# Column sums from high and low parts on TensorE, a rebuilt head and two banded last tiles in a fused conditioned-FFN kernel

**Profiler page.** The page is one execution under the profiler, slowest core; times in us unless marked ns, Lnnn a source line. Parts: engine busy times, 40 slices in busy tenths (PEclk is TensorE's granted clock), DMA queues, the critical chain, the costliest instruction groups (busy, mean ns, idle before and its releaser), DMA issues.

```text
span 182.3 us, 3428 instructions
## 1 busy us (share of the span) xinstructions
PE 175.9 (96%) x1248; PEld 171.4 (94%) x1248; DVE 111.9 (61%) x388; ACT 84.9 (47%) x182; POOL 95.5 (52%) x81
## 2 busy tenths in 40 slices
PE   7899979999999999999999999999999999999993
PEld 6487979999999999999999999999999999999992
DVE  2588967777555565665555656655556656655583
ACT  3855675774334543543345534543355445432400
POOL 8595654555444455554444455554444555546550
PEclk9999999999999999999999999999999999999999
DMA  6991004344333343443333434443334434221113
GB/s 172 362 328 74 18 14 131 116 129 135 99 102 93 112 129 120 129 131 117 94 99 97 129 124 124 129 129 100 102 80 126 133 117 129 76 72 58 58 61 115
DMA packets 18896, 21.26 MB, mean 117 GB/s; under 512 B 9272, under 2 KB 10168, under 8 KB 18880
## 3 DMA queue, kind: packets, MB, share of 16 engines
q1 hardware_dynamic: 10384, 18.91, 32.2%
q10 hardware_dynamic: 8496, 2.14, 5.5%
HBM read 10.82 MB, written 8.39 MB: 105 GB/s over the span
## 4 chain that ended last, share of the span: by engine, by line
PE 92%; ACT 4%; DVE 1%; ACTq 1%; issue 0%; POOL 0%; POOLq 0%
PE ps_o L592 56%; PE ps_y L577 15%; PE ps_o L603 12%; PE ps_o L658 2%; PE ps_o L539 1%; PE ps_o L533 1%; PE ps_o L565 1%; ACT L339 1%; ACTq L314 1%; ACT y_hi L292 1%; PE ps_o L618 1%; PE ps_o L573 1%; ACT mixm L196 1%; PE ps_o L664 0%; PE ps_y L547 0%
## 5 line engine op out<-in xcount | busy, mean ns | idle before, releaser
L255 POOL TENSOR_TENSOR xs<-xs,ab_row 128x512 f32<-128x512 f32 x32 | 40.9, 1279 | 71.4 <-ACT ab_row L301 70.0
L592 PE MATMUL ps_o<-proj_hi,y_hi 128*128 128x324 f32 x240 | 58.0, 323 | 0.0
L592 PE MATMUL ps_o<-proj_lo,y_hi 128*128 128x324 f32 x240 | 55.1, 310 | 0.0
L592 PE MATMUL ps_o<-proj_hi,y_lo 128*128 128x324 f32 x240 | 55.0, 310 | 0.0
L258 POOL TENSOR_TENSOR xs<-xs,b_base 128x512 f32<-128x512 f32 x32 | 41.7, 1303 | 4.6
L592 PEld LDWEIGHTS ps_o<-proj_hi,y_lo 128*128 128x128 f32 x240 | 40.2, 188 | 0.0
L483 DVE TENSOR_TENSOR xs<-ps_o,xs 128x512 f32<-128x512 f32 x30 | 20.7, 691 | 31.5 <-PE ps_o L603 31.5
L301 ACT ACTIVATE ab_row<-csum,abias 128x512 f32<-128x512 f32 x32 | 23.2, 726 | 35.5 <-issue 35.4
L592 PEld LDWEIGHTS ps_o<-proj_lo,y_hi 128*128 128x128 f32 x240 | 39.7, 189 | 0.0
L592 PEld LDWEIGHTS ps_o<-proj_hi,y_hi 128*128 128x128 f32 x240 | 39.3, 189 | 0.0
L292 ACT CAST y_hi<-ps_y 128x512 fp32r<-128x512 f32 x31 | 18.2, 587 | 44.9 <-PE ps_y L577 44.8
(11 more groups left out here) (99 smaller groups left out, 167.0 us busy)
## 6 DMA issues: line engine op xcount, KB each, us to landing
xs<-x_in_dram SPq DMA_DIRECT2D x32, 256.0 KB, 3.0
out_dram<-xs SPq DMA_DIRECT2D x30, 256.0 KB, 2.0
proj_raw<-proj_dram SPq DMA_DIRECT2D x4, 388.0 KB, 4.2
gT_parts<-g_parts ACTq DMA_TRANSPOSE x28, 2.3
lb_raw<-lora_b_dram SPq DMA_DIRECT2D x1, 256.0 KB, 5.6
b_base<-b_row_dram SPq DMA_DIRECT2D x1, 256.0 KB, 6.5
cond_sb<-cond_dram SPq DMA_DIRECT2D x1, 205.0 KB, 2.6
out_dram<-xs ACTq DMA_DIRECT2D x2, 81.0 KB, 1.8
```

The costliest lines, as they stand in the source:

```text
L255: nc.gpsimd.tensor_tensor(xs[:, t, :], xs[:, t, :], ab_row[:, t % 2, :], ALU.add).then_inc(x_ab_done, 1)
L592: mm = nc.tensor.matmul(ps_half(t, h), a[:, t % 2, c, :], b[:, c, h, :], start=(m < 2), stop=(m >= 6 * C - 2), skip_group_check=True)
```

**Old kernel.**

- time, median of 3 runs: 184.4 us (184.36 to 184.43)
- the profiled execution's own time: 184.21 us
- its span: 182.3 us
- TensorE matmul busy: 175.9 us (96%)
- VectorE, ScalarE, GpSimd busy: 111.9, 84.9, 95.5 us
- share of the chain that ended last: TensorE 92%, ScalarE 4%, VectorE 1%
- granted TensorE clock in all 40 slices: 9 (90% or more)

**Reference program.**

```python
# 128 samples, 32 channels, 512 features; 8 kernels of the conditioned layer; 8 experts of rank 16
h = gelu(cond_128 @ W0 + b0); h = gelu(h @ W1 + b1)
att = softmax(h @ W2 + b2)                               # [128, 8]
agg_w = einsum('bk,koi->boi', att, weight)               # a 32x32 mix of channels for each sample
agg_b = att @ bias_k
y = einsum('boi,bih->boh', agg_w, x) + agg_b[:, :, None]
base = y @ W_base.T + b_base
w = sparsemax(y @ W_router.T + b_router)                 # [.., 8]
h = einsum('bsd,edr->bser', y, lora_A)
expert = einsum('bser,bse,ero->bso', h, w, lora_B)
out = x + base + expert                                  # [128, 32, 512], float32
```

**Patch.** The condition weights come in twelve copies (three column groups, four terms of 8 rows each), and VectorE makes the high and low parts of them and of the attention weights, so that an aggregation is one fp32r matmul over 32 rows. GpSimd's sums of the four weight chunks are gone: TensorE multiplies a matrix of ones by the high and the low part of each chunk, 16 fp32r matmuls that accumulate in PSUM, placed at four points of the head. GpSimd makes the low parts of chunks 1, 2 and 3 (before: only 2), and the router biases first for 8 tiles, then for the rest. ScalarE starts tile 0's `g` before its copies for late tiles. Both last tiles are now computed in bands, one after the other, and are stored in one and three pieces (before: two and three).

```diff
-    K = wk.shape[0]
+    TERMS, GROUPS = 4, 3
+    ROWS = CH * GROUPS
+    K = CH // TERMS
+    assert wk.shape[0] == ROWS
...
-        ps_mid_last, ps_outer_last = ps_out(LAST)[:, 0, 0:HALF], ps_out(LAST)[:, 1, 0:HALF]
-        ps_small_last = ps_mid_last[:, SIDE:SIDE + 2 * SMALL].rearrange("p (h n) -> p h n", h=2)
-        ps_mid_base = ps_out(LAST)[:, 0, 0:2 * (HALF - SIDE)].rearrange("p (h n) -> p h n", h=2)[:, :, 0:SIDE]
-        ps_outer_base = ps_outer_last.rearrange("p (h n) -> p h n", h=2)
-        ps_gT_last = ps_y_all[:, LAST % 2, 256:256 + P]
-        ps_scratch_last = ps_out(LAST)[:, 0, :]
+        def ps_mid(t):
+            return ps_out(t)[:, 0, 0:HALF]
+        def ps_outer(t):
+            return ps_out(t)[:, 1, 0:HALF]
+        def ps_mid_small(t):
+            return ps_mid(t)[:, SIDE:SIDE + 2 * SMALL].rearrange("p (h n) -> p h n", h=2)
+        def ps_mid_base(t):
+            return ps_out(t)[:, 0, 0:2 * (HALF - SIDE)].rearrange("p (h n) -> p h n", h=2)[:, :, 0:SIDE]
+        def ps_outer_base(t):
+            return ps_outer(t).rearrange("p (h n) -> p h n", h=2)
+        def ps_gT_banded(t):
+            return ps_y_all[:, t % 2, 256:256 + P]
...
             sp.dma_start(cond_sb[:, :], cond).then_inc(cond_in, 16)
+            sp.dma_start(wk_raw[:, :], wk).then_inc(wk_in, 16)
             w = proj.shape[1] // C
             for c in range(C):
                 sp.dma_start(proj_raw[:, c, :], proj[:, c * w:(c + 1) * w]).then_inc(proj_in[c], 16)
-                if c == 0:
+                if c == 1:
                     sp.dma_start(const_sb[:, :], consts).then_inc(const_in, 16)
-                    sp.wait_ge(wk_zeroed, 1)
-                    sp.dma_start(wk_sb[0:K, :], wk).then_inc(wk_in, 16)
             load(1)
             load(2)
...
-            xs_last = xs[:, LAST:TILES + 1, :].rearrange("p t d -> p (t d)")
             sp.wait_ge(mid_done, 1)
-            sp.dma_start(mid(out_t[LAST]), mid(xs_last)).then_inc(stored, 16)
-            sp.wait_ge(half_done, 1)
-            sp.dma_start(out_t[LAST - 1][:, 0:BH], xs[:, LAST - 1, 0:BH]).then_inc(stored, 16)
-            sp.wait_ge(stored, 16 * (TILES + 3))
+            sp.wait_ge(outer_done, 1)
+            sp.dma_start(out_t[LAST - 1], xs[:, LAST - 1, :]).then_inc(stored, 16)
+            sp.wait_ge(mid_done, 2)
+            sp.dma_start(out_t[LAST][:, QUARTER:D - QUARTER], xs[:, LAST, QUARTER:D - QUARTER]).then_inc(stored, 16)
+            sp.wait_ge(outer_done, 2)
+            sp.dma_start(out_t[LAST][:, 0:QUARTER], xs[:, LAST, 0:QUARTER]).then_inc(stored, 16)
+            sp.wait_ge(stored, 16 * (TILES + 2))
...
+            def router_bias(tiles, done):
+                n = len(range(TILES)[tiles])
+                for h in range(2):
+                    zh = zb[:, tiles, EH * h:EH * h + EH]
+                    nc.gpsimd.tensor_tensor(zh, abias[:, tiles, :].broadcast_to([P, n, EH]),
+                                            csum_small[:, h, HH:SMALL].unsqueeze(1).broadcast_to([P, n, EH]),
+                                            ALU.mult).then_inc(zb_part, 1)
+                pool.wait_ge(zb_part, 2 * done)
+                nc.gpsimd.tensor_tensor(zb[:, tiles, :], zb[:, tiles, :], b_router.unsqueeze(1).broadcast_to([P, n, E]),
+                                        ALU.add).then_inc(zb_done, 1)
+            for c in range(1, C):
+                lo_proj(c)
             pool.wait_ge(abias_done, SPT)
             pool.wait_ge(csum_small_done, 1)
             pool.wait_ge(cond_in, 16)
-            for h in range(2):
-                zh = zb[:, :, EH * h:EH * h + EH]
-                nc.gpsimd.tensor_tensor(zh, abias[:, :, :].broadcast_to([P, TILES, EH]),
-                                        csum_small[:, h, HH:SMALL].unsqueeze(1).broadcast_to([P, TILES, EH]),
-                                        ALU.mult).then_inc(zb_part, 1)
-            pool.wait_ge(zb_part, 2)
-            nc.gpsimd.tensor_tensor(zb[:, :, :], zb[:, :, :], b_router.unsqueeze(1).broadcast_to([P, TILES, E]),
-                                    ALU.add).then_inc(zb_done, 1)
-            for t in range(TILES):
+            router_bias(slice(0, EARLY), 1)
+            residual(0)
+            residual(1)
+            router_bias(slice(EARLY, TILES), 2)
+            for t in range(2, TILES):
                 residual(t)
...
-            nc.scalar.activation(ex[:, :], lg[:, :], ACT.Exp, bias=nmx[:, :],
+            nc.scalar.activation(ps_ex, lg[:, :], ACT.Exp, bias=nmx[:, :],
                                  accum_out=esum[:, :]).then_inc(exp_done, 1)
...
             scale_csum(0)
-            hi_y(2)
             act.wait_ge(lb_in, 16)
             nc.scalar.copy(lb_hi[:, 0:D], lb_raw[:, :]).then_inc(lb_hi_done, 1)
+            hi_y(2)
+            part_g(0)
             late = slice(0, P // 2)
             nc.scalar.copy(agg_late[late], ps_agg[late, :, SPT * EARLY:]).then_inc(agg_act, 1)
+            scale_csum(1)
             act.wait_ge(mixm_zeroed, 2)
             act.wait_ge(agg_act, 1)
-            for t in range(LAST - 1):
-                if t > 0:
-                    hi_y(t + 2)
+            for t in range(1, LAST - 1):
+                if t == LAST - 2:
+                    scale_csum(t + 1)
+                hi_y(t + 2)
                 if t - 1 in BY_DMA:
                     join_g(t - 1)
                 if t in BY_DMA:
                     part_g(t)
-                scale_csum(t + 1)
+                if t < LAST - 2:
+                    scale_csum(t + 1)
                 if t not in BY_DMA:
                     hi_gT(t, ps_gT(t), t + 1)
-                if t < 4:
-                    for j, s in quadrants[2 * t:2 * t + 2]:
+                if t <= 4:
+                    for j, s in quadrants[2 * t - 2:2 * t]:
                         cp = late_mix(nc.scalar.copy, j, s)
-                    if t == 3:
+                    if t == 4:
                         cp.then_inc(mixm_act, 1)
             scale_csum(LAST)
-            hi_gT(LAST, ps_gT_last, LAST)
-            hi_gT(LAST - 1, ps_gT(LAST - 1), TILES)
-            row = out_t[LAST].rearrange("p (h n) -> p h n", h=2)
-            xs_last = xs[:, LAST:TILES + 1, :].rearrange("p t d -> p (t d)")
-            act.wait_ge(outer_done, 1)
-            act.dma_start(row[:, 0, 0:QUARTER], outer(xs_last)[:, 0]).then_inc(stored, 16)
-            act.dma_start(row[:, 1, BH - QUARTER:BH], outer(xs_last)[:, 1]).then_inc(stored, 16)
-            act.wait_ge(half_done, 2)
-            act.dma_start(out_t[LAST - 1][:, BH:D], xs[:, LAST - 1, BH:D]).then_inc(stored, 16)
+            hi_gT(LAST - 1, ps_gT_banded(LAST - 1), LAST)
+            hi_gT(LAST, ps_gT_banded(LAST), TILES)
+            act.wait_ge(outer_done, 2)
+            act.dma_start(out_t[LAST][:, D - QUARTER:D], xs[:, LAST, D - QUARTER:D]).then_inc(stored, 16)
...
+            dve.wait_ge(cond_in, 16)
+            dve.wait_ge(wk_in, 16)
+            nc.vector.tensor_scalar(wk_signed[:, :], wk_raw[:, :], sign[0:ROWS], None, ALU.mult).then_inc(wk_split, 1)
+            dve.wait_ge(wk_split, 1)
+            nc.vector.scalar_tensor_tensor(wk_terms[:, :], wk_raw[:, :], is_lo[0:ROWS], wk_signed[:, :].bitcast(F32),
+                                           ALU.mult, ALU.add).then_inc(wk_split, 1)
             dve.wait_ge(proj_in[0], 16)
             nc.vector.tensor_copy(proj_hi[:, 0, :, :], raw(0)).then_inc(proj_hi_done[0], 1)
             lo_proj(0)
...
-            dve.wait_ge(att_zeroed, 1)
-            nc.vector.tensor_scalar(att[:, 0:K], ex[:, :], rsum[:, :], None, ALU.mult).then_inc(att_done, 1)
+            att_hi, att_lo = att[:, :, 0, :], att[:, :, 1, :]
+            ex = ps_ex.unsqueeze(1).broadcast_to([B, 2 * GROUPS, K])
+            nc.vector.tensor_scalar(att_hi, ex, rsum[:, :], None, ALU.mult).then_inc(soft, 1)
+            dve.wait_ge(soft, 4)
+            nc.vector.scalar_tensor_tensor(att_lo, ex, rsum[:, :], att_hi.bitcast(F32),
+                                           ALU.mult, ALU.subtract).then_inc(att_done, 1)
...
-            lo_proj(1)
             dve.wait_ge(agg_mm, 1)
             dve.wait_ge(mixm_zeroed, 1)
             lay_out_mix(slice(0, EARLY), quadrants).then_inc(mixm_dve, 1)
...
-            lo_proj(3)
...
-            dve.wait_ge(zb_done, 1)
...
+            def route_banded(t):
+                route(t, ps_mid_small(t), route_scratch(ps_out(t)[:, 0, :], HALF), t + 1)
+            def finish_mid(t):
+                row = xs[:, t:t + 2, :].rearrange("p t d -> p (t d)")
+                dve.wait_ge(x_sum_done, t + 1)
+                dve.wait_ge(mid_mm, t - LAST + 2)
+                nc.vector.tensor_tensor(mid(row), ps_mid_base(t), mid(row), ALU.add).then_inc(mid_done, 1)
+            def finish_outer(t):
+                row = xs[:, t:t + 2, :].rearrange("p t d -> p (t d)")
+                dve.wait_ge(outer_mm, t - LAST + 2)
```

(161 more changed lines are left out.)

12 lines of the change are left out of this document (1 added, 11 removed).

**Predicted.** TensorE, without a pause from about 26 us, was taken as the bound, so only its own work, head pauses and the tail could count: 184.40 - 0.4 (head) - 1.0 (LoRA pause) + 0.15 (tail) = 183.15 us; predicted 183.1, range 182.4 to 183.9.

**Outcome.** Slower: a run takes 1.1% more time than it did.

| | before | after |
|---|---|---|
| time, median | 184.38 us (184.04 to 184.43, 4 runs) | 186.16 us (185.6 to 187.4, 4 runs) |
| ratio, 95% interval | | 1.0114 [1.0074, 1.0155] |
| the profiled execution's own time | 184.21 us | 186.63 us |
| its span | 182.3 us | 185.0 us |
| TensorE matmul busy | 175.9 us (96%) | 177.8 us (96%) |

The change made the kernel slower by 1.1%, and it spread the runs over 1.8 us where they had lain within 0.4 us.

What follows compares the result with a forecast made beforehand.

Steps and rivals of the forecast that it cites:

- the head's term: Work before the steady part: first mix 1.3 to 1.8 us earlier, less added column sums and possible load delay; gain 0.4 us.
- late chunks: Head, in the slower case: projection chunks delayed by the larger condition-weight load turn extra sums into path time, +1.2 us.
- the pause before the first LoRA product: End of the head: TensorE's 1.0 us pause goes, as g starts about 1.8 us sooner; gain 1.0 us.
- the tail: After the loop: five matmuls moved into the band and a later routing cost 0.2 us, less a small store gain; net 0.15 us.
- The extra column sums: Head: two chunks of column sums between the first mix and tile 0's projection, put at 1.2 us.
- the two waits for routing: Tail: the transpose of g for tile LAST-2 ahead of the g row's end, and a later routing; together 0.2 us.
- the steady part: The loop from about 26 us, where TensorE works without a pause: claimed to be left alone by the change, no term.
- The strongest way to a slower kernel: Head and tail: late projection chunks +1.2 us and tail routing +0.4 us, giving 184.9 us; chance of slower 0.07.
- routing waits: Tail, in the slower case: waits for routing cost 0.4 us more.

**Why the prediction was wrong.**

The prediction was 183.1 us (182.4 to 183.9), faster with a chance of 0.84; measured were 186.16 us.

**The main cause is TensorE's pace in the head.** The change puts the load of the condition weights, 192 KB, ahead of the first projection chunk, where one of 36 KB had stood behind it. TensorE had gone from warm-up work into tile 0 without a pause. Now it waited 0.35 us for the condition data (its warm-up began 0.18 us sooner and the data came 0.18 us later) and 0.38 us for that chunk, and then worked at 1.2 GHz until 12.50 us: 0.54 us for a half of an fp32 matmul of 324 columns, where the profile before had 0.27 us from tile 0 on. The first mix came at 17.14 us instead of 14.67. With the same order of work and of loads, two warm-up matmuls more and the clock at full from 4.83 us, it came at 14.08 us. So the longer stay at the lower clock cost 3.06 us of this head, more than the 2.7 us by which the span grew.

Two variants of the kernel after remove the loss in most runs. With the chunk loaded ahead of the condition weights, and their split on VectorE behind the chunk's, the median was 183.4 us; with the pauses filled by four warm-up matmuls, and the chunk landing no sooner, it was 183.69 us. Late data as such is not the cause: in the traced run of the second one the chunk came at 6.77 us, later than the 6.02 us of the kernel after.

The eight profiles, with the time from which the trace records the full clock ("rise"). One variant moves a single tile in SBUF, one adds unused tiles so that TensorE's operands lie where they lay before, and three fill the pauses or reorder the loads:

| kernel | TensorE's pauses ahead of the rise | full clock from | first mix | run |
|---|---|---|---|---|
| before | none | 5.12 us | 14.67 us | 184.21 us |
| before, with the new end | none | 6.75 | 14.96 | 185.0 |
| before, one tile moved | none | 7.86 | 15.03 | 184.07 |
| after | 0.35 and 0.38 us | 12.50 | 17.14 | 186.63 |
| after, tiles back in place | 0.96 | 10.85 | 16.50 | 187.53 (1.5 of it in the loop) |
| after, first pause filled | none (0.88 behind it) | 4.83 | 14.08 | 183.51 |
| after, both filled | none (0.92 behind it) | 5.57 | 14.75 | 184.16 |
| after, chunk loaded first | 0.16 | 4.83 | 13.67 | 183.21 |

Where TensorE paused for a third of a microsecond or more while it was still at 1.2 GHz, the rise came only at 10.85 and 12.50 us. Where it had worked on without such a pause, it came between 4.83 and 7.86 us. Once the clock was at full, pauses of 0.88 and 0.92 us did not bring it down. The old head is not always at full pace from tile 0 on either: in two of its three profiles the rise came behind the start of tile 0, but the first mix only 0.3 to 0.4 us later, as part of the lost time fell into its wait for the attention (0.85 us in the profile before, 0.59 and 0.05 us in the other two).

It is a matter of odds, not of a fixed cost. The change as it stands had none of 4 runs under 184.2 us; with only the first pause filled it was 2 of 6, with both filled 7 of 10, with the chunk loaded first 7 of 10. At odds of 7 in 10, none in four would come up in under 1% of cases. The kernel before had no run over 185.33 us in 31. The Trainium skill, TensorE: Matmul & The Clock Gate, section "What's actually happening", says that the array stands at 1.2 GHz by default, that sustained work releases it to 2.4 GHz, and that the point where it does so varies from run to run. The traces agree: every profile starts at 1.2 GHz (warm-up matmuls of 256 columns in fp32r are 0.21 us apart, and 0.12 us in the loop), and the old head alone rises at 5.12, 6.75 and 7.86 us. That a pause ahead of the rise delays it is the reading that fits all eight profiles and the counts; what exactly the chip asks for isn't shown. With both pauses filled, and with the chunk first, 3 of 10 runs each were still slower (184.75 to 186.58 us), and none of them was traced, so their cause stays open.

**The step that failed** is the head's term, where the prediction had the first mix 1.3 to 1.8 us earlier and weighed late chunks at up to 1.2 us. It priced every matmul at the full pace and took the new load for a delay of its own length. What it put at nothing was the lower clock, and that cost 3.06 us.

The term was too large at full pace too: the first mix then came 0.6 us earlier at best with the change's own order of loads, and 1.0 us with the chunk first. The nine fp32r aggregations took 0.6 us (13.55 to 14.16 us in the kernel after), the low end of the estimate. But one more chunk of tile 0's projection and one of column sums now stand ahead of them, 1.7 us at full pace in place of the 0.85 us pause. So even with the chunk loaded first they began at 10.06 us, where the old ones had begun at 8.96 us.

Nor would a fast head have made the sum right. The faster of the two traced runs with the change's own loads at full pace took 183.51 us, inside the stated range, but by terms that cancel: the head up to tile 4's mix, the pause before the first LoRA product included, cost 0.5 us where 0.4 and 1.0 us of gain had been put, the tail cost 0.6 us instead of 0.15, and the loop, which had no term, gave 1.5 us. That would have been luck.

**The extra column sums.** Two chunks of them stand between the first mix and tile 0's projection; they were put at 1.2 us, and from the first to the second mix it took 3.25 us instead of 2.06. That was right. TensorE stood idle for 1.03 us just ahead of the first mix, while ScalarE and VectorE copied the layout, and the parts that these sums read were ready at 13.82 us. With the sums put there, an estimate from these rows is a cost of 0.2 us (1.19 us of work in 1.03 us of idle time). No run tried it.

**The 1.0 us pause before the first LoRA product did not go.** The prediction had it vanish, for 1.0 us, because g starts its way about 1.8 us sooner. It did start sooner, by 0.8 us against the tile's own projection: the cast of the transposed g's high part began 1.4 us after tile 2's projection (27.02 and 25.66 us) where it had been 2.2 us (24.20 and 22.00). But VectorE's subtraction behind it then took 1.41 us instead of 0.66 us, and 0.9 us of pause stayed. The timeline after, GpSimd and VectorE:

```profile
27.35 1.27 POOL L275 TENSOR_TENSOR xs<-xs,b_base 128x512 f32<-128x512 f32 x1
27.36 1.41 DVE L475 TENSOR_TENSOR gT_lo<-gT,gT_hi 128x128 fp32r<-128x128 f32 x1
```

and before:

```profile
23.75 1.28 POOL L258 TENSOR_TENSOR xs<-xs,b_base 128x512 f32<-128x512 f32 x1
...
24.53 0.66 DVE L452 TENSOR_TENSOR gT_lo<-gT,gT_hi 128x128 fp32r<-128x128 f32 x1
```

Both times the subtraction ends 0.15 us behind GpSimd's addition, at 28.77 and 25.19 us, though in the loop it takes 0.29 us. It ended with GpSimd's instruction and not by its own length; being ready sooner only made it wait longer. The other profiles repeat it: 1.40 to 1.41 us in all five with the new order, 0.64 to 0.66 us in all three with the old. The Trainium skill, SBUF — State Buffer, section "SBUF: two separate sides", calls the port pair of VectorE and GpSimd an "exclusive lock", held for the whole instruction, and counts a VectorE operation with two SBUF inputs among those that need it. The rows agree: this subtraction reads two SBUF tiles, while y's, which reads one of its inputs from PSUM, took 0.69 us beside the same kind of addition and as long without one. No run took GpSimd's addition away, so this part rests on the traces.

**The tail** was put at 0.15 us and costs more: from the last mix to the end it took 0.62 us longer, and with the new end alone the kernel before went from 184.34 to 184.83 us (ratio 1.0016 [0.9999, 1.0034]). The prediction named the first of the two waits for routing and gave both 0.2 us. In the kernel after, the weight loads of the two transposes stood idle for 0.38 and 0.33 us, and the steps to these transposes were 0.42 and 0.38 us where projection matmuls come every 0.15 us.

**What nobody counted: the loop became 1.5 us faster.** The change took the 2,592 bytes of the chunk sums out of the allocation and altered the sizes of others, which moved the tiles behind them; a tile takes 5.11 us instead of 5.17, and 27 tiles took 139.09 us instead of 140.59. With unused tiles that put TensorE's operands back the loop took 140.60 us again. The chunk sums alone are not it: with only that tile moved in the kernel before, the loop took 140.29 us. Without this gain the change would have been slower by that much more. The prediction's sentence that the change leaves the steady part alone was true of the instructions and false of their time.

The strongest way to a slower kernel, as the prediction told it, was late chunks (+1.2 us) and routing waits (+0.4 us), 184.9 us; its own terms add up to 184.75 us. The late chunk had a part in it, but by the pace that followed and not by its own length.

**What to carry to other kernels.**

While TensorE was still at its lower level, waits of a few tenths of a microsecond went with a loss of 3 us here: keep what it needs next first in the queue of loads, or fill the wait, and read the pace from the steps between instructions, not from busy shares or the clock column. Judge a changed head by many runs, as its effect may be a matter of odds. And when a tile is added or removed, compare the loop's time per tile before crediting or blaming the edit.

**What the runs showed of the hardware that was not expected.**

- The place of tiles in SBUF changed TensorE's pace: 5.11 or 5.17 us a tile, 114 or 120 ns from one fp32r matmul of 256 columns to the next, with the same instructions. Moving one tile to the end of the allocation in the kernel before gave 0.3% (ratio 0.9971 [0.9955, 0.9987]). Which operand's place matters, and by what rule, stays open: with the projection and LoRA-B parts where they lie after the change, the kernel before still took 5.16 us a tile.
- The granted clock in the profile read 1.00 up to 12.50 us, a stretch in which every matmul step was twice as long as later: the trace's record of the clock had no entry yet.
- Pauses of TensorE of 0.88 and 0.92 us after the rise did not lower its clock. With pauses of 0.35 and 0.38 us, or one of 0.96 us, ahead of it, the rise came at 12.50 and 10.85 us; in the six other profiles it came at 4.83 to 7.86 us.
- A VectorE subtraction of 0.29 us took 1.41 us beside a GpSimd addition that had started 0.01 us before it, and ended 0.15 us behind it.
